# Graph attention: the step buffers and the output tile change places

## What was changed

The number of step buffers goes from three to four. The fourth lies in the 4,096 bytes of each partition of `spare` where `o` was; `o` moves into `h2t` behind `plus[0]`, and `neg` is named by another expression for the same place. No instruction is added or taken away, and ScalarE now waits for the chunk four places back.

```diff
-    NSB = 3
+    NSB = 4
...
-        step = [sb(f"step{i}", [P, 2, IW], BF16, scope) for i in range(NSB)]
+        step = [sb(f"step{i}", [P, 2, IW], BF16, scope) for i in range(NSB - 1)]
+        step.append(spare[:, 2 * IW:3 * IW].bitcast(BF16).rearrange("p (k i) -> p k i", k=2))
...
-        o = spare[:, 2 * IW:2 * IW + GB * F].rearrange("p (b f) -> p b f", b=GB)
-        neg = spare[:, 2 * IW + GB * F:2 * IW + 2 * GB * F].rearrange("p (b f) -> p b f", b=GB)
+        o = h2t[:, NC * CD:NC * CD + GB * F].rearrange("p (b f) -> p b f", b=GB)
+        neg = spare[:, 3 * IW:3 * IW + GB * F].rearrange("p (b f) -> p b f", b=GB)
```

## What the kernel has to compute

```python
Wh = (h @ W).reshape(N, H, D)                      # H = 4, D = 32
s_src = jnp.einsum('nhd,hd->nh', Wh, a_src)
s_dst = jnp.einsum('nhd,hd->nh', Wh, a_dst)
e = s_src[:, None, :] + s_dst[None, :, :]
e = jnp.where(e >= 0, e, ALPHA * e)
e = jnp.where(adj[:, :, None] > 0, e, NEG_INF)
attention = jax.nn.softmax(e, axis=1)
h_prime = jnp.einsum('ijh,jhd->ihd', attention, Wh)
x = x + jax.nn.elu(h_prime.reshape(N, H * D))
```

## Where the time went without the edit

| what | value |
|---|---|
| median of 3 runs | 1249.09 us (1247.24 to 1250.73) |
| profiled execution, its own time | 1246.69 us |
| its span in the trace | 1244.8 us |
| first and last step of ScalarE (start) | 779.6 us, 1219.3 us |
| TensorE busy over the span | 1124.8 us (90%) |
| VectorE busy over the span | 1124.9 us (90%) |
| ScalarE busy over the span | 849.7 us (68%) |
| mean of one step, L1173 | 1135 ns, 392 of them |

### One profiled run, no edit

One profiled execution on the slowest core, in us unless ns is written; L12 is line 12 of the kernel. 1 busy time (PEld: TensorE's weight loads), 2 busy tenths in 40 slices (PEclk: granted clock), 3 DMA queues, 4 the chain that ended last, 5 costly groups with the idle time before them and its releaser, 6 DMA issues. The chain is left out here.

```text
span 1244.8 us, 25046 instructions
## 1 busy us (share of the span) xinstructions
PE 1124.8 (90%) x9291; PEld 729.9 (59%) x9291; DVE 1124.9 (90%) x1533; ACT 849.7 (68%) x1102; POOL 65.9 (5%) x59
## 2 busy tenths in 40 slices
PE   2999999999999998999999554899999999999894
PEld 0344444443444443444443242899998999999894
DVE  6899999998999997999998478899999999999995
ACT  4766665554665663666652055999998999999892
POOL 3940000000000000000000004000000000000000
PEclk9999999999999999999999867899999999999998
DMA  8654554443554543445500006013401520241000
GB/s 269 223 184 141 167 174 143 162 144 120 176 185 139 170 142 130 154 145 161 169 37 2 2 29 277 36 35 131 177 2 53 196 111 19 102 178 61 19 2 18
DMA packets 39174, 148.91 MB, mean 120 GB/s; under 512 B 8820, under 2 KB 13556, under 8 KB 32884
## 3 DMA queue, kind: packets, MB, share of 16 engines
q1 hardware_dynamic: 39032, 147.02, 35.3%
HBM read 111.22 MB, written 35.72 MB: 118 GB/s over the span
## 5 line engine op out<-in xcount | busy, mean ns | idle before, releaser
L1130 PE MATMUL psum<-vals,hmat 128*128 128x165 f16 x4096 | 426.7, 238 | 39.2 <-DVE hmat L1207 25.8
L1130 PEld LDWEIGHTS psum<-vals,hmat 128*128 128x128 f16 x4096 | 317.1, 97 | 45.6 <-issue 35.1
L562 DVE TENSOR_TENSOR acc<-psum,acc 128x1024 f32<-128x1024 f32 x256 | 313.0, 1223 | 22.4 <-PE psum L321 12.4
L321 PE MATMUL psum<-pick,hparts 128*128 128x512 f16 x1024 | 265.5, 382 | 0.8 <-DVE acc L562 0.6
L352 PE MATMUL psum<-rest_pick,hparts 128*128 128x512 f16 x1024 | 251.2, 379 | 4.6 <-DVE acc L571 4.6
L250 ACT CAST code<-psum 128x512 f16<-128x512 f32 x256 | 150.0, 586 | 143.5 <-PE psum L306 143.3
L258 ACT CAST rest_code<-psum 128x512 f16<-128x512 f32 x256 | 151.5, 592 | 124.6 <-PE psum L340 124.6
L1173 ACT ACTIVATE step<-srow,dbig 128x1024 bf16<-128x1024 f32 x196 | 206.1, 1135 | 17.4 <-DVE hmat L1213 11.2
L1173 ACT ACTIVATE step<-wh,dbig 128x1024 bf16<-128x1024 f32 x196 | 205.3, 1135 | 12.7 <-DVE hmat L1213 12.7
L1133 PE MATMUL psum<-plus,mask 128*128 128x132 f16 x1024 | 211.0, 221 | 0.0
L1133 PE MATMUL psum<-acc,mask 128*128 128x132 f16 x1024 | 210.2, 220 | 0.0
(11 more groups left out here) (144 smaller groups left out, 856.9 us busy)
## 6 DMA issues: line engine op xcount, KB each, us to landing
adjs<-in_adj_t SPq DMA_DIRECT2D x128, 512.0 KB, 4.0
mask_t_dram<-mask_t SPq DMA_DIRECT2D x32, 1024.0 KB, 6.5
mask<-mask_t_dram SPq DMA_DIRECT2D x16, 2048.0 KB, 8.0
srow<-s_dram SPq DMA_DIRECT2D x4, 1024.0 KB, 5.5
wh<-s_dram SPq DMA_DIRECT2D x4, 1024.0 KB, 10.6
out_x<-wh SPq DMA_DIRECT2D x4, 512.0 KB, 3.4
last_row<-rest_code SPq DMA_DIRECT2D x64, 1.0 KB, 2.5
xs<-in_x SPq DMA_DIRECT2D x1, 256.0 KB, 3.1
```

The costliest lines, as they stand in the source:

```text
L321: last = nc.tensor.matmul(near_ps[s % 2][:, side * GW:(side + 1) * GW], hparts[:, WIN * window(u) + q, k, :], pick[half][r][:, q % 2, side ...
L562: nc.vector.tensor_tensor(acc_of(u), near_ps[s % 2], acc_of(u), ALU.max).then_inc(maxed, 1)
L1130: nc.tensor.matmul(banks[b][:, k * CH:(k + 1) * CH], m[:, k, b * P:(b + 1) * P], vals[:, c, 2 * a + k, :], start=(c == 0 and k == 0), stop ...
```

## Measured

The edit saved 0.94% of the run time.

The changed kernel takes 1237.17 us (median of 6 runs, 1232.66 to 1238.34) against 1249.26 us before (6 runs): ratio 0.9906, 95% interval 0.9892 to 0.9920, 12.1 us less. The profiled execution took 1238.25 us, its span is 1236.7 us. So the spans differ by only 8.1 us, and the sweeps have to be compared by themselves. The lines of the file lie one further down: L1173 is now L1174, L1207 L1208, and so on. The fourth buffer goes by the name `wh`, the tile it lies in, and `o` by `acc`, since `h2t` is laid over `acc`.

The account below looks back on a forecast made before the run. No engine was taken as the bound throughout; three are nearly level in the sweeps. Seven starts at 1.55 us gave at most 10.8 us, somewhat less expected, 9 us: from 1249.1 to 1240 us, range 1235 to 1248.

Parts of the forecast that it names:

- a ceiling of 10.8 us: At seven sweep starts, ScalarE can bring forward at most 7 x 1.55 = 10.8 us.
- the main wait: At sweep starts, ScalarE, its three buffers full, stands still while VectorE takes the sums: 23.9 us in 17 waits.
- ScalarE stands still while the sums are taken, and VectorE runs dry later.: In the sweeps, ScalarE stands still 23.9 us at starts; after catching up, VectorE runs dry for 12.6 us.
- One chunk of ScalarE, 1.55 us, brought forward at each of seven starts of a sweep, so at most 7 x 1.55 = 10.8 us, of which 9 are kept.: At seven sweep starts, a fourth buffer lets ScalarE go one chunk further: at most 10.8 us, 9 us expected.
- VectorE's 12.6 us of waits bound the gain.: In the sweeps, what shortens the end is bounded by VectorE's waits for steps, 11.1 and 1.5, together 12.6 us.
- TensorE's wait for the taken sums stays.: In the sweeps, TensorE's wait for sums taken out of PSUM, 10.2 us, was to stay.
- 1.01 us a step, 29 steps in 29.29 us.: Once VectorE has caught up in a sweep, the chain is ScalarE's: 29 steps in 29.29 us, 1.01 us each.
- VectorE's own work is then the limit.: In the sweeps, once its 12.6 us of waits are gone, VectorE's work limits; it is busy 52.0 to 53.4 of 55 us.
- A lower clock for a busier TensorE.: In eight sweeps, TensorE's clock falls 3%, costing 13 us, ending near 1253 us; chance of slower by over 0.3%: 0.04.

## Afterwards

### Why the prediction was right, and where its sum was off

The main cause of the 12.1 us is the number of step buffers. Where VectorE takes the sums out of PSUM, and where the two engines do the ELU, one of them is away from the chunks for 1.2 to 3.7 us at a time; with three buffers ScalarE had no room to lay up work against that, and with four it has room for one chunk more. With the fourth buffer alone, the output left where it was, the kernel took 1235.75 us; with the output moved alone it took 1248.84 us against 1249.30 us. Of the eight sweeps, three do the ELU of the group before as well; the others are called plain here.

The forecast was 9 us, under a ceiling of 10.8 us, and 12.1 us came: the direction and the main wait were right, but the gain lies above the sum's own ceiling, and that the range reached down to 1235 us is luck as far as the sum goes.

- *ScalarE stands still while the sums are taken, and VectorE runs dry later.* The first half is right: ScalarE's stand-still fell from 23.9 to 10.2 us, and since its work (51.23 us) and its stops (3.05 us) had made up all the 54.27 us of a plain sweep, most of these 13.7 us were time of the kernel. With the taking left out, plain sweeps took 52.24 us with three buffers and with four, so there the taking is what makes the fourth buffer worth its place. The second half misplaced the dry spells: of VectorE's 12.6 us, 5.9 us lay right behind ScalarE's ELU instructions, 4.4 us at the chunk just ahead of a taking, and 2.3 us in the first sweep. They fell to 2.8 us.
- *One chunk of ScalarE, 1.55 us, brought forward at each of seven starts of a sweep, so at most 7 x 1.55 = 10.8 us, of which 9 are kept.* This is the term that was mis-sized; 12.1 us came. Each of the seven starts was given the same worth, and the starts were taken for the only place. A plain sweep gave 1.06 us and not 1.55, because TensorE took over the chain there. A sweep with an ELU gave 2.61 us, because the buffer covers a second pause: with the taking left out, such a sweep still fell from 53.61 to 52.08 us by the fourth buffer. ScalarE's two ELU instructions are most of what that sweep costs extra: with three buffers and these two left out, it took 55.27 us in place of 57.32. VectorE's waits of 0.50 and 1.46 us right behind them were in the trace of before. They had been counted in the 12.6 us, but put down to the starts.
- *VectorE's 12.6 us of waits bound the gain.* The number held, the reason only in part: 12.6 - 2.8 = 9.8 us of the waits went. The rest lies in VectorE's busy time, which fell from 52.64 to 52.18 us in a plain sweep and from 54.46 to 54.27 us in one with an ELU, 4 x 0.46 + 3 x 0.19 = 2.4 us, for the same work. Instructions that follow each other without a gap overlap a little in these traces (one of 1.22 us is followed after 1.14 us), and fewer gaps mean more such overlap; how much of the 2.4 us that makes was not separated. So the waits of an engine are not a strict bound.
- *TensorE's wait for the taken sums stays.* Wrong: it fell from 10.2 to 5.7 us. Before, VectorE waited for the step of chunk 1 just ahead of the taking, so it took the sums later, and TensorE waits for them. Six such waits, 4.4 us together, are gone, and TensorE's wait fell by 4.5 us; that the one made the other fits, but was not tested alone. The row of one such moment in the kernel before, VectorE in the order of time:

```profile
947.18 1.22 DVE L1207 TENSOR_TENSOR hmat<-step,mask 128x2048 f16<-128x2048 bf16 x1 [0.71 <-ACT step L1173]
```

- *1.01 us a step, 29 steps in 29.29 us.* Misread: the chain's piece ends soon after the last step's start. In the order of time these 29 steps take 30.27 us from the first start to the last end, so (30.27 - 1.13) / 28 = 1.04 us from one to the next, and a chunk is 1.59 us, not 1.55. The Trainium skill, ScalarE: Activation LUTs, section What ACT_TABLE_LOAD costs, gives 280 + 0.833 x 1024 = 1133 ns for such an instruction and an overlap of about 93 ns with the next, from which 1.04 us is an estimate. The trace agrees, with 1134 ns for one step and 1.04 us from one to the next.
- *VectorE's own work is then the limit.* Half right. It is nearly so in a sweep with an ELU, where VectorE is busy for 54.27 of 54.71 us; 63% of the chain of waits there still goes through ScalarE's steps. With a fifth buffer VectorE is busy for 54.10 of 54.20 us, and then it is the limit. A plain sweep is TensorE's: 93% of the chain, and 53.21 us against the 52.24 us in which TensorE worked without a gap once the taking was left out.
- *A lower clock for a busier TensorE.* It did not come: the granted clock is 1.00 in both kinds of sweep after the change, that is, of its two levels the upper one, 2.4 GHz.

The Trainium skill, Perfetto Trace Analysis, section Identifying the Most-Contended Engine, wants TensorE judged by its arithmetic against the peak and by the busy share of its weight loads, not by that of its matmuls. Here the two shares tell the same: in a plain sweep the weight loads were busy for 96% before and 98% after (52.20 us of 54.27 and of 53.21, overlapping loads counted once), the matmuls for 97% and 99% (52.74 us). The arithmetic against the peak was not worked out.

### What to carry to other kernels

A ring of buffers between two engines is to be sized by the pauses in which either is called away, not by the mean of their work, as far as no third engine holds the stretch; look in the trace for each such place and price it on its own, since here two kinds of sweep gained 1.06 and 2.61 us from the same buffer. Neither total of waits is the gain in advance: of the stand-still of the engine that fills the ring 13.7 of 23.9 us went, of the dry spells of the one that empties it 9.8 of 12.6 us. That 12.6 us lies close to the 12.1 us gained is partly chance, since 2.3 us of it lie in the first sweep, which gained nothing. Where the filling engine has no other idle time, its stand-still is time of the kernel, and the part that stays depends on which engine takes over. Stop adding buffers when another engine holds the stretch: the fifth one brought 0.5 us to a sweep with an ELU and nothing to a plain one.

### What the runs showed of the hardware

With the taking left out, TensorE kept one pace through a whole sweep, 768 matmuls in 52.24 us or 68 ns each at a granted clock of 1.00, though the records give 220 to 236 ns for a single one on average: they overlap, and a pace has to be read from a stretch without gaps. Where the output and the fourth buffer lay made no difference that these runs show: with three buffers the sweeps took 54.3 and 57.3 us with the output in either place, with four 53.2 and 54.7 us with the fourth buffer in either place.
